# Attention scores of two units in two row groups, weighted sums of two units interleaved, PSUM divided anew

## The chip, the cores and the metric

The kernel runs on one core of a Trainium2 chip. The metric is the device time of one execution of the whole program in microseconds (us). A core has TensorE (matmuls, written PE in the profile, its weight loads PEld), VectorE (DVE), ScalarE (ACT), GpSimd (POOL) and SyncE (SP, which issues DMAs here). Each engine takes its own instructions in order; they wait for each other through semaphores. TensorE writes its results to PSUM, which has 8 banks of 512 float32 columns on 128 partitions.

## What is computed

The reference passes an image batch x of shape (4, 16, 512, 512) through four layers: window attention with an MLP, a pair of 3x3 convolutions with a residual, ten steps of a curvature flow, and a second pair of convolutions. Only the first layer is touched by the change. Its core, for windows of 8x8 pixels (64 tokens), 16 channels, 2 heads of 8 channels:

```python
x = x + depthwise_conv3x3(x, pos_w) + pos_b
win = windows_of_8x8(x @ color1.T * alpha1 + beta1)      # (B * 4096, 64, 16)
q, k, v = split(win @ qkv_w.T + qkv_b)                   # per head 8 channels
attn = softmax((q * 8 ** -0.5) @ k.T)                    # 64 x 64 per window and head
out = (attn @ v) @ proj_w.T + proj_b
x = x + out
x = x + gelu((x @ color2.T * alpha2 + beta2) @ fc1_w.T + fc1_b) @ fc2_w.T + fc2_b
```

## The kernel before

The layer works on 64 strips of 8 image rows (`STRIPS`). The 128 partitions hold 8 groups of 16 channels: 4 images times 2 halves of the width. A strip then has 32 windows per group (`WIN`), taken four at a time in 8 quads (`QUADS`). Within a quad there are four units, one for each pair of groups (gp = 0 to 3, partitions 32 gp to 32 gp + 31), so a strip has 32 units (`UNITS`), and a unit covers four windows (j = 0 to 3) of two groups and two heads.

On each engine the order of a strip is written out by hand. TensorE (lines 208 to 335) goes through the units: `values` (v for the next quad, once a quad), `scores` of unit u+2, `turn` of unit u (four transposes of the exponentials), `weighted` of unit u-1 (eight matmuls onto the output bank), and, once a quad, `sums` (row sums of the exponentials onto the same bank). VectorE (`shifted`) takes the row maximum of a unit's scores and subtracts it; between units it works on the position convolution of the next strip, one of nine taps (`pos`) behind every third unit, and once a quad divides the outputs by the row sums (`divided`). ScalarE takes the exponential, copies the transposed tiles out of PSUM (`turned`), copies v (`fill_v`) and inverts the row sums by a logarithm and an exponential (`inverse`). Behind the units comes the strip's tail: projection, q and k of the next strip (`project_qk`, `fill_q` on ScalarE, `fill_k` on VectorE), 16 hidden matmuls with gelu, and 4 output blocks. POOL adds position sums and residuals; SP loads and stores.

The scores of a unit contract over all 128 partitions: `qz` holds q four times, once for each gp, with zeros in the 96 partitions of the other groups, so that one matmul with all 128 rows of `kz` yields the scores of two groups alone. ScalarE fills it with four instructions of 32 partitions for each of four chunks of a strip.

PSUM's banks: scores in 0 and 1, transposes in 2 and 3, outputs with row sums in 4 and 5, v in 6 and 7; the tail goes round through 6, 7, 2, 3 (`tail_bank`). Every float32 matmul of the program stands in the profile as two matmul records and two weight loads.

Of the kernel before, what the change touches and what calls it, by code (L numbers as in the profile page):

```python
# [12 lines left out]
ACT = mybir.ActivationFunctionType  # L13
# [16 lines left out]
TOK = WS * WS  # L30
# [4 lines left out]
WIN = GW // WS  # L35
STRIPS = H // WS
QUADS = WIN // 4
UNITS = QUADS * 4
CH = 4
VSLOT = 48  # L40
VECS = ["alpha1", "beta1", "alpha2", "beta2", "pos_b", "proj_b", "fc2_b", "q_b", "k_b", "v_b", "fc1_b"]
# [3 lines left out]
def layer0(nc, es, src, dst, vecs, color1, color2, qkv, proj, fc1, fc2, consts, tag="l0"):  # L45
# [3 lines left out]
    def sb(name, shape, dt=F32):  # L49
        return es.enter_context(nc.sbuf_tensor(f"{tag}_{name}", shape, dt))  # L50

    def sem(name):
# [5 lines left out]
    blk = {n: sb(f"blk_{n}", s) for n, s in (("color1", [128, 128]), ("color2", [128, 128]), ("qkv", [128, 3, 128]),  # L58
                                             ("proj", [128, 128]), ("fc1", [128, GROUPS * HID]),
                                             ("fc2", [128, 32]))}  # L60
    wqkv = sb("wqkv", [128, 3, 128])
    whid = sb("whid", [128, GROUPS * HID])
    bias = sb("bias", [128, 9])
# [2 lines left out]
    acc = sb("acc", [128, WS, GW])  # L66

    xs = [sb(f"xs{b}", [128, WIN, TOK]) for b in range(2)]
    qz = sb("qz", [128, 4, WIN, TOK])
    kz = sb("kz", [128, 4, WIN, TOK])  # L70
    pr = [sb(f"pr{b}", [128, 8, TOK]) for b in range(4)]
    top = sb("top", [128, 4, 8])
    pt = [sb(f"pt{b}", [128, 8, TOK]) for b in range(8)]
    inv = [sb(f"inv{b}", [128, 4 * TOK]) for b in range(2)]
    vz = [sb(f"vz{b}", [128, 4, GROUPS, VSLOT]) for b in range(2)]
# [3 lines left out]
    out = sb("out", [128, WS, GW + 2])  # L79
    zeros = sb("zeros", [128, C * B * WP // 128])  # L80
    ps = es.enter_context(nc.psum_tensor(f"{tag}_ps", [128, 8, 512], F32))
    s_bank, t_bank, o_bank, x_bank = (lambda n: n % 2), (lambda n: 2 + n % 2), (lambda n: 4 + n % 2), \
        (lambda n: 6 + n % 2)

    zeroed, w_in, border = sem("zeroed"), sem("w_in"), sem("border")
    color_done, fold_mm, folded, bias_mm, biased = (sem(n) for n in ("color_done", "fold_mm", "folded", "bias_mm",
# [9 lines left out]
    SCALE = HD ** -0.5  # L96
# [4 lines left out]
    def need(engine, semaphore, value):  # L101

        if not isinstance(value, int) or value > 0:
            engine.wait_ge(semaphore, value)

    def flat(t):
        return t.rearrange("p a b -> p (a b)")
# [18 lines left out]
    TAIL += [("hid", m) for m in range(12, 16)] + [("out", 2), ("out", 3)]  # L126

    def tail_bank(kind, n):
        return (6, 7, 2, 3)[TAIL.index((kind, n)) % 4]

    def released(engine, use, i):

        kind, n = use
        s, v = {"v": (v_done, i * 16 + (2 * n + 2)), "proj": (x1_done, i * CH + (n + 1)),
                "q": (q_done, i * 16 + (16 + 4 * n + 4)), "k": (k_done, i * 16 + (16 + 4 * n + 4)),
                "hid": (gelu_done, i * 16 + (n + 1)), "out": (mlp_done, i * CH + (n + 1))}[kind]
        need(engine, s, v)

    ZEROED = [*blk.values(), qz, kz, *vz, out, zeros]

    block = es.enter_context(nc.Block())

# [48 lines left out]
    def _(pe):  # L191
# [26 lines left out]
        def values(i, q, b):  # L218

            if q == 0:  # L220
                need(pe, q_done, i * 16 + 16)
                need(pe, k_done, i * 16 + 16)
            if q < 2:
                released(pe, TAIL[q - 4], i - 1)
            else:
                released(pe, ("v", q - 2), i)
            for j in range(4):
                w = q * 4 + j
                for h in range(HEADS):
                    mm = nc.tensor.matmul(ps[h * TOK:(h + 1) * TOK, x_bank(q), j * 128:(j + 1) * 128],  # L230
                                          xs[b][:, w, :], wqkv[:, 2, :], start=True, stop=True)
            mm.then_inc(v_mm, 1)

        def scores(i, u):

            need(pe, sub_done, i * UNITS + (u - 1))
            q, gp = divmod(u, 4)
            for j in range(4):
                w = q * 4 + j
                mm = nc.tensor.matmul(ps[(j % 2) * TOK:(j % 2 + 1) * TOK, s_bank(u), (j // 2) * 256:(j // 2 + 1) * 256],  # L240
                                      qz[:, gp, w, :], kz[:, :, w, :], start=True, stop=True)
            mm.then_inc(s_mm, 1)

        def turn(i, u):


            if u < 2:
                released(pe, TAIL[u - 2], i - 1)
            else:
                need(pe, pt_done, i * UNITS + (u - 1))  # L250
            pe.wait_ge(exp_done, i * UNITS + (u + 1))
            for n in range(4):
                mm = nc.tensor.transpose(ps[:, t_bank(u), n * 128:(n + 1) * 128],  # L253
                                         pr[u % 4][:, 2 * n:2 * n + 2, :].rearrange("p a t -> p (a t)"), ident)
            mm.then_inc(t_mm, 1)

        def weighted(i, u):

            q, gp = divmod(u, 4)
            if gp == 0:  # L260
                need(pe, o_done, i * QUADS + (q - 1))
            pe.wait_ge(v_done, i * 16 + (2 * q + 2))
            pe.wait_ge(pt_done, i * UNITS + (u + 1))
            for j in range(4):
                w = q * 4 + j
                for gs in range(2):
                    v0 = C * (1 - gs)
                    col = (j // 2 * 2 + gs) * 2 + j % 2
                    mm = nc.tensor.matmul(ps[gp * 32:(gp + 1) * 32, o_bank(q), j * TOK:(j + 1) * TOK],  # L269
                                          vz[q % 2][:, j, 2 * gp + gs, v0:v0 + 32], pt[u % 8][:, col, :],  # L270
                                          start=gs == 0, stop=gs == 1)
            mm.then_inc(pv_mm, 1)

        def sums(i, q):

            for gs in range(2):
                for gp in range(4):
                    e = pt[(4 * q + gp) % 8][:].rearrange("p (a s b) t -> p s a (b t)", a=2, s=2)[:, gs]
                    mm = nc.tensor.matmul(ps[gp * 32:(gp + 1) * 32, o_bank(q), 256:512].rearrange(
                                              "p (a t) -> p a t", a=2),  # L280
                                          summer[:, gs, :], e, start=gs == 0, stop=gs == 1)
            mm.then_inc(sum_mm, 1)

        def strip(i, b, more):
            values(i, 0, b)
            scores(i, 0)
            scores(i, 1)
            for u in range(UNITS):
                if u % 4 == 0 and u // 4 + 1 < QUADS:
                    values(i, u // 4 + 1, b)  # L290
                if u + 2 < UNITS:
                    scores(i, u + 2)
                turn(i, u)
                if u:
                    weighted(i, u - 1)
                    if u % 4 == 0:
                        sums(i, u // 4 - 1)
            weighted(i, UNITS - 1)
            sums(i, QUADS - 1)
            for n in range(CH):  # L300
                pe.wait_ge(o_done, i * QUADS + 2 * n + 2)
                if n < 2:
                    released(pe, ("v", QUADS - 2 + n), i)
                else:
                    pe.wait_ge(pt_done, i * UNITS + (UNITS - 3 + n))
                nc.tensor.matmul(ps[:, tail_bank("proj", n), :], blk["proj"][:], chunk(att, n), start=True, stop=True
                                 ).then_inc(proj_mm, 1)
            if more:
                project_qk(i + 1, 1 - b)
            tail = TAIL if more else [use for use in TAIL if use[0] not in ("q", "k")]  # L310
            for k in range(3 * CH if more else CH, len(tail)):
                kind, n = tail[k]
                released(pe, tail[k - 4], i)
                if kind == "hid":
                    pe.wait_ge(x1_done, i * CH + (n // 4 + 1))
                    nc.tensor.matmul(ps[:, tail_bank(kind, n), :], whid[:, (n % 4) * 128:(n % 4 + 1) * 128],
                                     chunk(x1, n // 4), start=True, stop=True).then_inc(hid_mm, 1)
                else:
                    pe.wait_ge(gelu_done, i * 16 + (4 * n + 4))
                    for m in range(4):  # L320
                        mm = nc.tensor.matmul(ps[32 * m:32 * m + 32, tail_bank(kind, n), :], blk["fc2"][:],
                                              hid[n % 2][:, m, :], start=True, stop=True)
                    mm.then_inc(out_mm, 1)
# [9 lines left out]
    def _(act):  # L333
        def fill_q(i, n):

            need(act, s_mm, i * UNITS)
            act.wait_ge(qk_mm, i * 8 + (2 * n + 1))
            for gp in range(4):
                r = slice(32 * gp, 32 * gp + 32)
                nc.scalar.activation(  # L340
                    flat(qz[r, gp, 8 * n:8 * n + 8, :]), ps[r, tail_bank("q", n), :],
                    ACT.Identity, bias=bias[r, 0:1], scale=SCALE).then_inc(q_done, 1)

        def fill_v(i, q):
            need(act, pv_mm, i * UNITS + (4 * q - 4))
# [1059 lines left out]
```

## Time and profile before

| | |
|---|---|
| runs of the kernel | 37307.34 us, median of 3 (37305.64 to 37313.83) |
| profiled execution | 37304.08 us, its span 37302.3 us |
| TensorE busy | 33074.8 us, 89% of the span |
| VectorE busy | 27860.4 us, 75% |
| ScalarE busy | 26203.0 us, 70% |
| POOL busy | 3862.8 us, 10% |
| granted TensorE clock, mean | 0.949 |

The first layer fills the first 8,500 us of the span; the convolutions and the flow follow. Busy time is the time in which an instruction of the engine is recorded as running; records of matmuls overlap, since they are pipelined, so that the distance from one block of matmuls to the next says more than the length of a record. The granted clock is the share of full speed (2.4 GHz) that TensorE was given; 0.5 is 1.2 GHz.

### The profile page before, as it was taken

What the parts mean: (1) busy time and instruction counts of PE and PEld (TensorE: products, weight loads), DVE (VectorE), ACT (ScalarE), POOL (GpSimd) and SP (SyncE); (2) the same over time, 40 slices, a digit from 0 to 9 for tenths busy, and PEclk for the clock granted to TensorE, in tenths of its full rate; (3) what the DMA queues carried; (4) which work ended last, traced back from release to release, by engine and by line L of the source; (5) the groups of instructions that cost most, each with busy time, mean ns of one, the idle gap of its engine ahead of it and who ended that gap; (6) DMA issues with size and microseconds to landing.
All of it is one profiled execution on the core that took longest, in us unless ns stands there. A gap on an engine that the chain in (4) does not pass through costs nothing. (4 is left out here: it accounts for less than half of the span.)

```text
span 37302.3 us, 503229 instructions
## 1 busy us (share of the span) xinstructions
PE 33074.8 (89%) x184242; PEld 24703.3 (66%) x184242; DVE 27860.4 (75%) x21612; ACT 26203.0 (70%) x21895; POOL 3862.8 (10%) x3524
## 2 busy tenths in 40 slices
PE   8999999999988888888888888888888888888888
PEld 5666666556676766767676676766767676676765
DVE  5666666662588888888888888888888888888844
ACT  5555555554287877878787787877878787787842
POOL 0000000000011111111111111111111111111100
PEclk9999999999999999999999999999999999999999
DMA  1111111115866666666666666666666666666668
GB/s 20 20 20 20 20 20 21 20 18 180 249 118 121 118 122 123 118 122 117 123 117 124 123 117 123 117 122 124 118 121 118 121 118 123 123 117 123 117 191 258
DMA packets 1105290, 4012.31 MB, mean 108 GB/s; under 512 B 99648, under 2 KB 597952, under 8 KB 763840
## 3 DMA queue, kind: packets, MB, share of 16 engines
q0 software_dynamic: 706560, 2849.55, 40.0%
q1 hardware_dynamic: 359200, 877.37, 9.1%
q10 hardware_dynamic: 38272, 269.24, 2.5%
q8 instruction: 713, 11.68, 0.1%
q14 instruction: 545, 4.46, 0.0%
HBM read 719.58 MB, written 405.28 MB: 30 GB/s over the span
## 5 line engine op out<-in xcount | busy, mean ns | idle before, releaser
L1041 PE MATMUL l_ps<-l_hi,l_mats 128*128 128x510 f32 x46240 | 13195.8, 400 | 3556.2 <-ACT l_d_uyy L1070 2110.2
L1041 PE MATMUL l_ps<-l_lo,l_mats 128*128 128x510 f32 x46240 | 13065.6, 397 | 0.0
L1041 PEld LDWEIGHTS l_ps<-l_hi,l_mats 128*128 128x128 f32 x46240 | 8804.6, 192 | 5827.3 <-ACT l_d_uyy L1070 2230.0
L1041 PEld LDWEIGHTS l_ps<-l_lo,l_mats 128*128 128x128 f32 x46240 | 8820.3, 191 | 2047.2
L500 DVE TENSOR_REDUCE l_top<-l_ps 128x8 f32<-128x512 f32 x2048 | 1407.9, 687 | 2695.8 <-PE l_ps L240 2695.3
L1252 DVE SCALAR_TENSOR_TENSOR l_d_uxx<-l_d_uxx,l_scl,l_d_uy 128x2040 f32<-128x2040 f32 (+1 forms) x800 | 1618.0, 2022 | 1876.2 <-DMA l_d_uxx<-l_uxy 1757.5
L1092 ACT ACTIVATE l_d_uy<-l_g,l_cst 128x2040 f32<-128x2040 f32 (+1 forms) x800 | 1396.5, 1746 | 2282.2 <-DVE l_g L1208 2282.2
L358 ACT ACTIVATE l_pt<-l_ps 128x512 f32<-128x512 f32 x2048 | 1220.4, 596 | 1831.8 <-PE l_ps L253 1828.6
L269 PE MATMUL l_ps<-l_pt,l_vz 128*32 128x64 f32 x32768 | 2196.6, 220 | 0.0
L240 PE MATMUL l_ps<-l_kz,l_qz 128*64 128x256 f32 x16384 | 2195.2, 390 | 0.0
L1178 POOL DMA_DIRECT2D l_u<-l_d_uxx x800 | 966.2, 1208 | 11114.4 <-DVE l_d_uxx L812 10017.9
L269 PEld LDWEIGHTS l_ps<-l_pt,l_vz 128*32 128x32 f32 x32768 | 1876.2, 110 | 332.7 <-issue 331.7
L385 ACT ACTIVATE l_pr<-l_pr 128x512 f32<-128x512 f32 x2048 | 1283.2, 627 | 844.3 <-DVE l_pr L503 833.1
L1084 ACT ACTIVATE l_uy<-l_d_uy 128x2040 f32<-128x2040 f32 (+1 forms) x800 | 1320.9, 1651 | 788.1 <-DMA l_d_ux<-l_uy 773.5
L1070 ACT ACTIVATE l_d_uxy<-l_ps 128x2040 f32<-128x2040 f32 (+1 forms) x800 | 1287.4, 1609 | 659.9 <-PE l_ps L1041 658.6
L1261 DVE SCALAR_TENSOR_TENSOR l_d_ux<-l_d_ux,l_scl,l_g 128x2040 f32<-128x2040 f32 (+1 forms) x800 | 1618.1, 2023 | 157.6 <-DMA l_d_ux<-l_uy 124.0
L1057 ACT ACTIVATE l_hi<-l_u 128x2056 fp32r<-128x2056 f32 (+1 forms) x800 | 1324.3, 1655 | 577.6 <-DMA l_u<-planes 554.5
L1207 DVE TENSOR_TENSOR l_d_ux<-l_d_ux,l_d_uy 128x2040 f32<-128x2040 f32 (+1 forms) x800 | 1566.7, 1958 | 164.9 <-ACT l_uy L1084 164.9
L1228 DVE SCALAR_TENSOR_TENSOR l_uy<-l_uy,l_d_uxx 128x2040 f32<-128x2040 f32 (+1 forms) x800 | 1572.3, 1965 | 109.9 <-DVE l_g L1208 24.1
L1200 DVE TENSOR_TENSOR l_lo<-l_u,l_hi 128x2056 fp32r<-128x2056 f32 (+1 forms) x800 | 1578.3, 1973 | 54.0 <-ACT l_hi L1057 53.1
L503 DVE TENSOR_TENSOR l_pr<-l_ps,l_top 128x512 f32<-128x512 f32 x2048 | 1416.7, 692 | 212.8
L1236 DVE SCALAR_TENSOR_TENSOR l_d_uxx<-l_d_uxx,l_d_uyy 128x2040 f32<-128x2040 f32 (+1 forms) x800 | 1572.6, 1966 | 0.6
(169 smaller groups left out, 52294.6 us busy)
## 6 DMA issues: line engine op xcount, KB each, us to landing
l_uy<-l_ux POOLq DMA_DIRECT2D x640, 1024.0 KB, 7.5
l_d_uxx<-l_uxy POOLq DMA_DIRECT2D x640, 1024.0 KB, 10.0
l_d_ux<-l_uy POOLq DMA_DIRECT2D x640, 1024.0 KB, 9.4
l_u<-l_d_uxx POOLq DMA_DIRECT2D x640, 1020.0 KB, 8.0
l1a_in<-planes SPq DMA_DIRECT2D x85, 1028.0 KB, 4.8
l1b_in<-planes SPq DMA_DIRECT2D x85, 1028.0 KB, 10.5
l3a_in<-planes SPq DMA_DIRECT2D x85, 1028.0 KB, 4.8
l3b_in<-planes SPq DMA_DIRECT2D x85, 1028.0 KB, 11.0
```

The lines of the kernel that those rows point to most:

```text
L240: mm = nc.tensor.matmul(ps[(j % 2) * TOK:(j % 2 + 1) * TOK, s_bank(u), (j // 2) * 256:(j // 2 + 1) * 256], qz[:, gp, w, :], kz[:, :, w, :] ...
L269: mm = nc.tensor.matmul(ps[gp * 32:(gp + 1) * 32, o_bank(q), j * TOK:(j + 1) * TOK], vz[q % 2][:, j, 2 * gp + gs, v0:v0 + 32], pt[u % 8][: ...
L500: nc.vector.tensor_reduce(t, s, AX_X, ALU.max, negate=True).then_inc(mx_done, 1)
L503: nc.vector.tensor_tensor(pr[u % 4][:], s, t.unsqueeze(2).to_broadcast([128, 8, TOK]), ALU.add).then_inc(sub_done, 1)
L1041: mm = nc.tensor.matmul(psum[:, banks(k, o).start + j, 0:NW], mats[:, int(k == STRIP_KIND), index[vert, f / div], :], part[b][:, j, 2 + x: ...
L1092: nc.scalar.activation(dk, gg, ACT.Square, bias=one).then_inc(act_done, 1)
L1200: nc.vector.tensor_tensor(lo[slot[k]][:], u[k][:], hi[slot[k]][:].bitcast(F32), ALU.subtract).then_inc(lo_done, 1)
L1207: nc.vector.tensor_tensor(ux, ux, uy, ALU.mult).then_inc(product, 1)
L1228: nc.vector.scalar_tensor_tensor(out=y2, in0=y2, scalar=1.0, in1=uxx, op0=ALU.add, op1=ALU.mult).then_inc(dve_done, 1)
L1236: nc.vector.scalar_tensor_tensor(out=uxx, in0=uxx, scalar=-1.0, in1=uyy, op0=ALU.mult, op1=ALU.mult).then_inc(dve_done, 1)
L1252: nc.vector.scalar_tensor_tensor(out=uxx, in0=uxx, scalar=scl[:, 6:7], in1=uy, op0=ALU.mult, op1=ALU.mult).then_inc(dve_done, 1)
L1261: nc.vector.scalar_tensor_tensor(out=ux, in0=ux, scalar=scl[:, 7:8], in1=gg, op0=ALU.mult, op1=ALU.mult).then_inc(dve_done, 1)
```

## The change

Scores of two units, a pair, are issued in one loop: each matmul contracts over the 32 partitions of its own gp, so the two units of a pair use two different row groups of the array, and their matmuls alternate. `qz` becomes `qt`, q once, without zeros, which ScalarE fills with one instruction a chunk. The weighted sums of a pair are issued in one loop as well, alternating between the two units' 32-column groups. TensorE's loop runs over 16 pairs: values, scores of the next pair, two turns, weighted sums of the pair before, sums. PSUM: scores in banks 0 to 3, transposes in 4 and 5, outputs in 6 alone, v in 7 alone; the tail goes round through 7, 4, 5, 6. The waits follow the new banks; the order of the other engines' instructions is unchanged.

```diff
+PAIRS = UNITS // 2
-    qz = sb("qz", [128, 4, WIN, TOK])
+    qt = sb("qt", [128, WIN, TOK])
-    s_bank, t_bank, o_bank, x_bank = (lambda n: n % 2), (lambda n: 2 + n % 2), (lambda n: 4 + n % 2), \
-        (lambda n: 6 + n % 2)
+    s_bank, t_bank, o_bank, x_bank = (lambda n: n % 4), (lambda n: 4 + n % 2), (lambda n: 6), (lambda n: 7)
-        return (6, 7, 2, 3)[TAIL.index((kind, n)) % 4]
+        return (7, 4, 5, 6)[TAIL.index((kind, n)) % 4]
-    ZEROED = [*blk.values(), qz, kz, *vz, out, zeros]
+    ZEROED = [*blk.values(), kz, *vz, out, zeros]
         def values(i, q, b):
...
-            if q < 2:
-                released(pe, TAIL[q - 4], i - 1)
+            if q == 0:
+                released(pe, TAIL[-4], i - 1)
             else:
-                released(pe, ("v", q - 2), i)
+                released(pe, ("v", q - 1), i)
-        def scores(i, u):
+        def scores(i, p):
-            need(pe, sub_done, i * UNITS + (u - 1))
+            need(pe, sub_done, i * UNITS + (2 * p - 2))
             for j in range(4):
-                w = q * 4 + j
-                mm = nc.tensor.matmul(ps[(j % 2) * TOK:(j % 2 + 1) * TOK, s_bank(u), (j // 2) * 256:(j // 2 + 1) * 256],
-                                      qz[:, gp, w, :], kz[:, :, w, :], start=True, stop=True)
-            mm.then_inc(s_mm, 1)
+                for u in (2 * p, 2 * p + 1):
+                    q, gp = divmod(u, 4)
+                    w, r = q * 4 + j, slice(32 * gp, 32 * gp + 32)
+                    mm = nc.tensor.matmul(
+                        ps[(j % 2) * TOK:(j % 2 + 1) * TOK, s_bank(u), (j // 2) * 256:(j // 2 + 1) * 256],
+                        qt[r, w, :], kz[r, :, w, :], start=True, stop=True)
+                    if j == 3:
+                        mm.then_inc(s_mm, 1)
-        def weighted(i, u):
+        def weighted(i, p):
-            if gp == 0:
-                need(pe, o_done, i * QUADS + (q - 1))
+            q, half = divmod(p, 2)
+            if half == 0:
+                if q:
+                    pe.wait_ge(o_done, i * QUADS + q)
+                else:
+                    released(pe, TAIL[-1], i - 1)
             pe.wait_ge(v_done, i * 16 + (2 * q + 2))
-            pe.wait_ge(pt_done, i * UNITS + (u + 1))
+            pe.wait_ge(pt_done, i * UNITS + (2 * p + 2))
             for j in range(4):
                 for gs in range(2):
...
-                    mm = nc.tensor.matmul(ps[gp * 32:(gp + 1) * 32, o_bank(q), j * TOK:(j + 1) * TOK],
-                                          vz[q % 2][:, j, 2 * gp + gs, v0:v0 + 32], pt[u % 8][:, col, :],
-                                          start=gs == 0, stop=gs == 1)
-            mm.then_inc(pv_mm, 1)
+                    for gp in (2 * half, 2 * half + 1):
+                        mm = nc.tensor.matmul(ps[gp * 32:(gp + 1) * 32, o_bank(q), j * TOK:(j + 1) * TOK],
+                                              vz[q % 2][:, j, 2 * gp + gs, v0:v0 + 32], pt[(4 * q + gp) % 8][:, col, :],
+                                              start=gs == 0, stop=gs == 1)
+                        if j == 3 and gs == 1:
+                            mm.then_inc(pv_mm, 1)
         def strip(i, b, more):
             values(i, 0, b)
             scores(i, 0)
-            scores(i, 1)
-            for u in range(UNITS):
-                if u % 4 == 0 and u // 4 + 1 < QUADS:
-                    values(i, u // 4 + 1, b)
-                if u + 2 < UNITS:
-                    scores(i, u + 2)
-                turn(i, u)
-                if u:
-                    weighted(i, u - 1)
-                    if u % 4 == 0:
-                        sums(i, u // 4 - 1)
-            weighted(i, UNITS - 1)
+            for p in range(PAIRS):
+                if p % 2 == 0 and p // 2 + 1 < QUADS:
+                    values(i, p // 2 + 1, b)
+                if p + 1 < PAIRS:
+                    scores(i, p + 1)
+                turn(i, 2 * p)
+                turn(i, 2 * p + 1)
+                if p:
+                    weighted(i, p - 1)
+                    if p % 2 == 0:
+                        sums(i, p // 2 - 1)
+            weighted(i, PAIRS - 1)
             sums(i, QUADS - 1)
         def fill_q(i, n):
-            for gp in range(4):
-                r = slice(32 * gp, 32 * gp + 32)
-                nc.scalar.activation(
-                    flat(qz[r, gp, 8 * n:8 * n + 8, :]), ps[r, tail_bank("q", n), :],
-                    ACT.Identity, bias=bias[r, 0:1], scale=SCALE).then_inc(q_done, 1)
+            nc.scalar.activation(flat(qt[:, 8 * n:8 * n + 8, :]), ps[:, tail_bank("q", n), :],
+                                 ACT.Identity, bias=bias[:, 0:1], scale=SCALE).then_inc(q_done, 1)
```

## Rows read from the trace of the kernel before

**Rows 1.** Busy time by stretch, first layer: start:end, length, engines, granted clock, DMA.

```profile
3000.00:4000.00 1000.00, 970.44 (x9505) 603.93 (x9503) 604.11 (x764) 577.62 (x1015) 65.40 (x38) 1.00 0.13 19
```

**Rows 2.** List of waits, 2000 to 4000 us: total us, times, longest.

```profile
DVE l_top L500 <- PE l_ps L240: 641.2, 276, 24.0
```

**Rows 3.** Timeline of TensorE over one quad: start us, busy us, instruction, records.

```profile
3072.09 0.91 PE L269 MATMUL l_ps<-l_pt,l_vz 128*32 128x64 f32 x13
...
3073.96 1.08 PE L240 MATMUL l_ps<-l_kz,l_qz 128*64 128x256 f32 x8
3074.97 0.66 PE L253 MATMUL l_ps<-l_cst,l_pr 128*128 128x128 f32 x4
3075.56 1.08 PE L269 MATMUL l_ps<-l_pt,l_vz 128*32 128x64 f32 x16
3076.57 1.08 PE L240 MATMUL l_ps<-l_kz,l_qz 128*64 128x256 f32 x8
...
3081.80 1.09 PE L230 MATMUL l_ps<-l_wqkv,l_xs 128*64 128x128 f32 x16
3082.72 1.03 PE L240 MATMUL l_ps<-l_kz,l_qz 128*64 128x256 f32 x8
...
3084.27 0.91 PE L269 MATMUL l_ps<-l_pt,l_vz 128*32 128x64 f32 x13
```

**Rows 4.** Timeline of VectorE in the same quad.

```profile
3075.09 0.69 DVE L500 TENSOR_REDUCE l_top<-l_ps 128x8 f32<-128x512 f32 x1 [1.99 <-PE l_ps L240]
...
3076.49 2.34 DVE L482 SCALAR_TENSOR_TENSOR l_acc<-l_xt,l_vec,l_acc 128x2048 f32<-128x2048 f32 x1
3078.75 0.68 DVE L500 TENSOR_REDUCE l_top<-l_ps 128x8 f32<-128x512 f32 x1
...
3080.15 0.41 DVE L511 TENSOR_TENSOR l_att<-l_ps,l_inv 128x256 f32<-128x256 f32 x1
3080.48 0.68 DVE L500 TENSOR_REDUCE l_top<-l_ps 128x8 f32<-128x512 f32 x1
```

**Rows 5.** Timeline of all engines at a strip's head.

```profile
3007.87 1.09 PE L230 MATMUL l_ps<-l_wqkv,l_xs 128*64 128x128 f32 x16
...
3009.88 0.69 DVE L500 TENSOR_REDUCE l_top<-l_ps 128x8 f32<-128x512 f32 x1 [17.74 <-PE l_ps L240]
3010.01 0.78 ACT L349 ACTIVATE l_vz<-l_ps 64x256 f32<-64x256 f32 x2
...
3010.67 0.69 DVE L503 TENSOR_TENSOR l_pr<-l_ps,l_top 128x512 f32<-128x512 f32 x1
...
3011.40 0.63 ACT L385 ACTIVATE l_pr<-l_pr 128x512 f32<-128x512 f32 x1 [0.61 <-DVE l_pr L503]
```

**Rows 6.** Timeline at the end of the same strip's attention.

```profile
3099.66 0.38 ACT L366 ACTIVATE l_inv<-l_ps 128x256 f32<-128x256 f32 x1
...
3100.39 0.61 ACT L385 ACTIVATE l_pr<-l_pr 128x512 f32<-128x512 f32 x1
...
3104.95 3.70 PE L306 MATMUL l_ps<-l_att,l_blk_proj 128*128 128x512 f32 x8
3105.12 0.38 ACT L366 ACTIVATE l_inv<-l_ps 128x256 f32<-128x256 f32 x1 [2.16 <-PE l_ps L279]
```

**Rows 7.** Timeline of the strip's tail, three engines.

```profile
3109.55 11.24 ACT L340 ACTIVATE l_qz<-l_ps,l_bias 32x512 f32<-32x512 f32 x16 [3.60 <-PE l_ps L215]
...
3110.41 11.59 DVE L491 TENSOR_SCALAR l_kz<-l_ps,l_cst,l_bias 128x512 f32<-128x512 f32 x16 [0.97 <-PE l_ps L215]
...
3126.54 1.06 PE L321 MATMUL l_ps<-l_hid,l_blk_fc 128*32 128x512 f32 x8
```

**Rows 8.** Timeline of the program's start.

```profile
3.94 6.88 DVE L447 MEMSET l_qz<- 128x8192 f32 x1 [1.66 <-issue]
```

**Rows 9.** Timeline of weight loads in the tail.

```profile
3005.94 0.16 PEld L321 LDWEIGHTS l_ps<-l_hid,l_blk_fc 128*32 128x32 f32 x8 [0.76 <-ACT l_hid L401]
```

**Rows 10.** Timeline of TensorE behind two idle stretches.

```profile
499.78 1.98 PE L230 MATMUL l_ps<-l_wqkv,l_xs 128*64 128x128 f32 x16 [4.59 <-issue]
501.54 3.15 PE L240 MATMUL l_ps<-l_kz,l_qz 128*64 128x256 f32 x16
...
9379.49 0.90 PE L646 MATMUL l1b_ps<-l1b_hi,l1b_w_hi 128*96 128x512 f32 x3 [1.69 <-issue]
```

More of the change, by code:

```diff
@@ L134, in released @@
         s, v = {"v": (v_done, i * 16 + (2 * n + 2)), "proj": (x1_done, i * CH + (n + 1)),
-                "q": (q_done, i * 16 + (16 + 4 * n + 4)), "k": (k_done, i * 16 + (16 + 4 * n + 4)),
+                "q": (q_done, i * CH + (CH + n + 1)), "k": (k_done, i * 16 + (16 + 4 * n + 4)),
                 "hid": (gelu_done, i * 16 + (n + 1)), "out": (mlp_done, i * CH + (n + 1))}[kind]
         need(engine, s, v)
-    ZEROED = [*blk.values(), qz, kz, *vz, out, zeros]
+    ZEROED = [*blk.values(), kz, *vz, out, zeros]
     block = es.enter_context(nc.Block())
@@ L220, in values @@
             if q == 0:
-                need(pe, q_done, i * 16 + 16)
+                need(pe, q_done, i * CH + CH)
                 need(pe, k_done, i * 16 + 16)
-            if q < 2:
-                released(pe, TAIL[q - 4], i - 1)
+            if q == 0:
+                released(pe, TAIL[-4], i - 1)
             else:
-                released(pe, ("v", q - 2), i)
+                released(pe, ("v", q - 1), i)
             for j in range(4):
@@ L232, in values @@
             mm.then_inc(v_mm, 1)
-        def scores(i, u):
-            need(pe, sub_done, i * UNITS + (u - 1))
-            q, gp = divmod(u, 4)
+        def scores(i, p):
+            need(pe, sub_done, i * UNITS + (2 * p - 2))
             for j in range(4):
-                w = q * 4 + j
-                mm = nc.tensor.matmul(ps[(j % 2) * TOK:(j % 2 + 1) * TOK, s_bank(u), (j // 2) * 256:(j // 2 + 1) * 256],
-                                      qz[:, gp, w, :], kz[:, :, w, :], start=True, stop=True)
-            mm.then_inc(s_mm, 1)
+                for u in (2 * p, 2 * p + 1):
[6 more added lines that the diff above has]
+                        mm.then_inc(s_mm, 1)
         def turn(i, u):
             if u < 2:
-                released(pe, TAIL[u - 2], i - 1)
+                released(pe, TAIL[u - 3], i - 1)
             else:
@@ L255, in turn @@
             mm.then_inc(t_mm, 1)
-        def weighted(i, u):
-            q, gp = divmod(u, 4)
-            if gp == 0:
-                need(pe, o_done, i * QUADS + (q - 1))
+        def weighted(i, p):
[5 more added lines that the diff above has]
+                    released(pe, TAIL[-1], i - 1)
             pe.wait_ge(v_done, i * 16 + (2 * q + 2))
-            pe.wait_ge(pt_done, i * UNITS + (u + 1))
+            pe.wait_ge(pt_done, i * UNITS + (2 * p + 2))
             for j in range(4):
-                w = q * 4 + j
                 for gs in range(2):
@@ L301, in strip @@
                 pe.wait_ge(o_done, i * QUADS + 2 * n + 2)
[L302 to L305, printed above, removed]
+                if n == 0:
+                    released(pe, ("v", QUADS - 1), i)
+                elif n < 3:
+                    pe.wait_ge(pt_done, i * UNITS + (UNITS - 2 + n))
                 nc.tensor.matmul(ps[:, tail_bank("proj", n), :], blk["proj"][:], chunk(att, n), start=True, stop=True
```

## The prediction

> **What bounds the kernel now.** I read the granted clock and busy time by stretch first, to see which engine fills the attention layer: TensorE is busy 970 of 1000 us at a granted clock of 1.00, VectorE 604, ScalarE 578 [rows 1]. Then the list of waits, to see who waits: VectorE waited 641 us in 2,000 us for the scores of line 240 [rows 2]; no TensorE matmul of the attention loop stands high in it. Then the timeline of TensorE over one quad (four units), for what a block costs from its start to the start of the next [rows 3]. Weighted sums (16 records of 64 columns, one column group after another's turn) take 1.01 us (3075.56 to 3076.57 is where the next scores start, and scores take as long: 3073.96 to 3074.97). Transposes (4 records of 128 columns) take 0.59. So 1024 column steps cost 1.01 us and 512 cost 0.59: 0.00083 us a step and 0.16 us for each change of block shape. Scores are 8 records of 256 columns, 2048 steps, and also take 1.01: their two column groups (j even and odd) run abreast. Weighted sums and row sums together take 1.87 (3072.09 to 3073.96), which is 2 x 1024 steps and one change: the four column groups of the row sums run four abreast. A quad takes 12.18 us (3072.09 to 3084.27), all of it TensorE blocks end to end. A strip's attention runs from 3007.87 to 3104.95, 97.08 us [rows 5, 6], 64 strips.
>
> VectorE's work per unit is 1.40 us (reduce 3078.75 to the next step at 3080.15), a position tap adds 2.26 (3076.49 to 3078.75), the division 0.33 [rows 4]. So a faster TensorE soon meets other limits.
>
> **The change part by part.** *Scores.* A pair is 16 records of 256 columns. If the two row groups run abreast as the column groups do, that is 4 abreast, 1024 steps, 1.01 us where two blocks took 2.02. No run of a row group stands in this trace; the bounds are two abreast (2048 steps, 1.86 us) and none (4096 steps, 3.55 us). I take four abreast, because the nearest row, the row sums, keeps four independent tiles going at once. *Weighted sums.* A pair is 32 records of 64 columns in two column groups: 1.01 where two took 2.02, between that and 1.86 if they don't overlap. *Transposes* of a pair follow each other: 1.01 for 1.17. *Values* lose their shared shape with the scores: 1.01 for 0.92 (3081.80 to 3082.72). Per quad TensorE then needs 2 x 1.01 (scores) + 2 x 1.01 (turns) + 1.01 + 1.87 (weighted, sums) + 1.01 = 7.93 us for 12.18.
>
> It doesn't get that time. VectorE alone needs 4 x 1.40 + 0.33 + 4/3 x 2.26 = 8.9 us in a quad with taps. And the new division of PSUM ties the engines in a ring. There is one bank for the outputs (6), so `weighted` of the first pair of quad q waits (o_done) until VectorE has divided quad q-1; and VectorE comes to that division only behind `shifted` of unit 4q+4, the first unit of quad q+1. Queued behind this wait on TensorE are `values` of quad q+2 and the scores of units 4q+6 and 4q+7, and VectorE waits for those. I follow the ring from one such `weighted` to that of the next quad. Latencies: scores start to reduce start 1.13 (3073.96 to 3075.09) [rows 3, 4]; VectorE's second step to ScalarE's exponential 0.73 (3010.67 to 3011.40) [rows 5]; the exponential to the transpose about 0.70 (0.63 of it the instruction); division to release 0.41 + 0.04, estimated from its row.
> - Through VectorE: weighted 1.01, values 1.01, scores to reduce 1.13, two units 2.80, a tap 2.26, a third unit 1.40, division 0.45: **10.06 us**.
> - Where the tap (one in three units) falls behind the third unit: weighted 1.01, values 1.01, scores 1.01, two turns 1.01, weighted and sums 1.87, next scores to reduce 1.13, unit 1.40, tap 2.26, division 0.45: **11.15 us**.
>
> Taps stand at every third unit and a quad has four, so the second comes once in three quads: 10.42 on average for 12.18. A strip: its head up to the first such `weighted` is 2.01 to the first reduce (3007.87 to 3009.88) [rows 5], three units 4.20 with the short first tap 1.25 and a reduce 0.79, 0.25 because the second `values` now waits for ScalarE's copy of the first (its one bank; it starts at 3010.01), 0.73, 0.70, turn 0.59, then weighted, values, scores, turns 4.04, weighted and sums 1.87, 1.13 + 1.40 + 2.26 + 0.45: 21.67. Five rounds, 4 x 10.06 + 11.15 = 51.39. The end: weighted, scores, turns 3.03, weighted and sums 1.87, 0.17 to ScalarE's logarithm (3104.95 to 3105.12), 0.73 for the inverse (3099.66 to 3100.39) [rows 6], exponential 0.70, turn 0.59, last weighted 1.01, weighted and sums 1.87: 9.97. Together **83.0 us for 97.1**, 14.05 x 64 = 899 us less.
>
> *q in one instruction.* Twelve of 16 ScalarE instructions of a strip's 11.24 us go, about 8.4 us. This is worth nothing: VectorE's k fill takes 11.59 us from 3110.41 to 3122.0 [rows 7], and the fourth hidden matmul (behind the fourth k bank) can't start earlier; the output block then starts 5 matmuls later, at about 3126.4 for 3126.54. I put it at 0.1 us a strip, 6 in all. If the k fill were gone too, TensorE would lose only its waits there, some 2 us a strip. *The zeroing of qz* (6.88 us and 1.66 before it [rows 8]) stands ahead of all loads: 8.5 us, once. `qt` needs none, being written whole. *Loads and stores* of strips keep their order on SP's queue; the last tap stands behind unit 26 of 32, before and after, so POOL's sum and the next load move with the strip. Layers 1 to 3 are untouched.
>
> Sum, against the profiled execution's 37304.1: 37304.1 - 899 - 6 - 8.5 = 36,390.6; the runs' median is 3.2 higher, 36,394. I add a few us for the clock (below): **36,400 us**.
>
> One rule speaks against the interleaved weighted sums. The 16 records of a weighted block stand 63 ns apart, those of `values` 58 ns [rows 3], and a pair of weighted sums in 0.85 us needs 27 ns. The Trainium skill, "TensorE: Matmul & The Clock Gate", section "Wait — 56ns, not 53.3ns?", says that with hardware decode off each MATMUL costs about 62 ns of issue, and that starts are never closer than about 25 ns. By the first figure 32 records take 1.98 us and the pair gains nothing; by the second 0.80 and it gains all. The trace: eight weight loads of line 321 are over in 0.16 us [rows 9], so bursts issue far faster than 62 ns; the steps alone explain 63. So I keep 1.01, and give the other its chance as a rival.
>
> The same page, section "Part 3: Packing small matmuls — row/col tiling", gives 3.07 times for four row groups. As an estimate from it, two would give 1.53 and a score pair 1.32 us; the total would be some 36,610. No row here shows it; the sum keeps 1.01.
>
> **The rivals.**
> - *Row groups don't run abreast* (only the column groups do): scores 1.86, 0.85 more. The rounds become 10.91, twice, and 11.15 + 1.70 = 12.85: 11.56 a quad, 8 x 1.14 = 9.1 us a strip more, 583: **36,980**. For it: nothing in this trace shows two row groups at once, and each float32 matmul is two records on the same tile. Against: row sums have the same two records and go four abreast.
> - *Weighted pairs don't overlap*: 1.86 again, the same increments, **36,980**. For it: the issue of many short records. Against: rows 9.
> - *Slower: alternating row groups break the overlap that the column groups have.* The order is (j0,u0), (j0,u1), (j1,u0), so each matmul changes the row group. If a change lets nothing run beside it, 4096 steps, 3.55 us a pair for 2.02. TensorE's path then rules: 11.15 - 2.26 + 2 x 2.54 = 13.97, and 16.23 with the tap: 14.7 a quad for 12.18, 20 us a strip: **38,600**. It decides from a score pair of about 2.3 us. For it: a change of shape costs 0.16 us in these rows. Against: a change of column group costs none.
> - *The clock falls in the new waits.* Each round leaves TensorE idle about 2 us, in one or two waits. After 4.59 us idle at the loop's edge `values` took 1.98 us for 1.09, half speed (1.2 GHz for 2.4), and the two score blocks behind them 3.15 for about 2.1: 1.9 us for one fall; after 1.69 us idle in a later layer the matmuls kept their pace (0.90 for three) [rows 10]. One fall a quad would cost up to 15 us a strip, 970: up to **37,370**; one in six quads, 36,560.
>
> **How the numbers follow.** Forecast 0.64, with its own range 36,250 to 36,650 (latencies of the ring 10% shorter or longer, the 1.32 us, a few falls of the clock). Row groups not abreast 0.10; weighted not overlapping 0.08; the clock 0.06; slower 0.12. A measurement tells 0.2%, 75 us, from no change. Faster takes the first three and most of the clock's: 0.86; same 0.02; slower 0.12. The range for 8 in 10 runs from 36,230 to 37,060: it takes in both cases at 36,980 and leaves out the slower case, a bad clock, and a little below.
>
> **What would show it.** Right: score blocks of 16 records in about 1.0 us with four starts close together; weighted pairs in 1.0; a quad of 10.4 us; TensorE busy some 75% in this layer, idle before `weighted` with VectorE's division (line of `divided`) as releaser; VectorE's wait for scores shrunk; granted clock 1.00. Wrong: score blocks of 1.9 or 3.5 us, the clock at 0.5 inside attention, or TensorE still without waits. I would also be wrong if the ring is looser than I drew it: then a quad goes down to VectorE's 8.9 us and the total to about 35,900.

## The result and the profile after

The changed kernel takes 36,913.0 us (median of 4 runs, 36,902.1 to 36,923.1) against 37,310.6: the ratio is 0.9893, 95% interval 0.9879 to 0.9908. It is faster, by 398 us or 1.1%, where some 907 were forecast. The time lies 513 us above the predicted one, inside the wide range (36,230 to 37,060) and outside the forecast's own (36,250 to 36,650).

The page of the changed kernel: engine totals, then busy time and granted clock in 40 slices.

```profile
PE 31714.1 (86%) x184242; PEld 23807.2 (64%) x184242; DVE 27804.2 (75%) x21611; ACT 25623.6 (69%) x21127; POOL 3885.1 (11%) x3524
...
PE   7888888889888888888888888888888888888888
...
PEclk9999899899999999999999999999999999999999
```

Nothing in these lines points to a cause; the rows by stretch do. The next fence has busy time by stretch, 1,000 to 7,000 us, then four consecutive quads of one strip (columns as in [rows 1]).

```profile
1000.00:7000.00 6000.00, 5083.45 (x59196) 3115.06 (x59191) 3754.58 (x4810) 3206.37 (x5805) 419.80 (x236) 0.90 0.15 21
...
3129.36:3140.60 11.24, 8.30 (x145) 5.82 (x144) 10.24 (x13) 7.02 (x14) 0.00 (x0) 1.00 0.01 1
3140.60:3152.26 11.66, 9.85 (x144) 7.11 (x145) 7.84 (x11) 5.26 (x11) 0.00 (x0) 0.85 0.01 2
3152.26:3162.36 10.10, 8.71 (x144) 6.08 (x144) 7.84 (x11) 6.13 (x13) 0.00 (x0) 0.95 0.01 2
3162.36:3174.70 12.34, 9.41 (x145) 6.84 (x144) 10.19 (x12) 6.67 (x14) 0.00 (x0) 0.90 0.02 3
```

The granted clock of the layer is 0.90 where it was 1.00 [rows 1]. The first quad, at 1.00, takes 11.24 us and the third, at 0.95 with a fall at its very end, 10.10: the two rounds of the ring as drawn (11.15 and 10.06). The second is a round of 10.1 that took 11.66 at 0.85, the fourth one of 11.25 that took 12.34 at 0.90. TensorE's timeline from the first weighted pair of the first of these quads to that of the third shows where:

```profile
3129.36 1.09 PE L275 MATMUL l_ps<-l_pt,l_vz 128*32 128x64 f32 x32
3130.37 1.09 PE L230 MATMUL l_ps<-l_wqkv,l_xs 128*64 128x128 f32 x16
3131.40 1.09 PE L241 MATMUL l_ps<-l_kz,l_qt 32*64 32x256 f32 x16
3132.42 1.09 PE L256 MATMUL l_ps<-l_cst,l_pr 128*128 128x128 f32 x8
...
3135.32 1.09 PE L241 MATMUL l_ps<-l_kz,l_qt 32*64 32x256 f32 x16
3136.35 0.66 PE L256 MATMUL l_ps<-l_cst,l_pr 128*128 128x128 f32 x4
3137.96 0.66 PE L256 MATMUL l_ps<-l_cst,l_pr 128*128 128x128 f32 x4 [0.95 <-ACT l_pr L389]
3140.60 1.68 PE L275 MATMUL l_ps<-l_pt,l_vz 128*32 128x64 f32 x32 [1.99 <-DVE l_att L515]
3142.22 1.98 PE L230 MATMUL l_ps<-l_wqkv,l_xs 128*64 128x128 f32 x16
...
3152.26 1.09 PE L275 MATMUL l_ps<-l_pt,l_vz 128*32 128x64 f32 x32 [0.78 <-DVE l_att L515]
```

A score pair (L241, 32 rows) takes 1.02 us from its start to the next block, a weighted pair (L275) 1.01, as forecast: 16 records of two row groups and two column groups run four abreast, and 32 short records of two column groups two abreast. Behind the two waits, 0.95 us for the exponential and 1.99 for VectorE's division, weighted sums and values run at half speed: 1.62 us (3140.60 to 3142.22) and 1.98 for 1.09. That is what loop edges alone did before [rows 10], and it now happens 4.5 times a strip on average. By the record of the granted clock, all 271 falls that come more than 3 us into a strip's attention begin within a wait of 0.8 to 2.0 us or at most 1.2 us behind one.

Over 64 strips, from the first values to the projection, attention takes 91.5 us (97.4 before, 97.1 away from loop edges), 23.8 of them at half clock, as the trace's record of the granted clock gives it. A round runs from a quad's first weighted pair to the next quad's; the head is what stands ahead of the first such pair (the prediction's head took in the first round too). Without a fall they take: head 10.57, then 11.25, 10.10, 10.10, 11.25, 10.10, 10.10, and the end 2.73; the round ahead of the end takes 7.60 without a fall in a run below, and hardly ever escapes one here. Sum 83.8 us, where 83.0 were forecast.

### The profile page after: what moved, and what is told of

Its sections match the earlier page's. It is cut to its first block and busy times, and to the rows that moved or that the text cites. A ratio compares the mean times of both kernels' runs of the same rounds, so it can differ in the third digit from the quotient of the medians.

```text
span 36921.2 us, 499698 instructions
## 1 busy us (share of the span) xinstructions
PE 31714.1 (86%) x184242; PEld 23807.2 (64%) x184242; DVE 27804.2 (75%) x21611; ACT 25623.6 (69%) x21127; POOL 3885.1 (11%) x3524
## 5 line engine op out<-in xcount | busy, mean ns | idle before, releaser
L256 PE MATMUL l_ps<-l_cst,l_pr 128*128 128x128 f32 x8192 | 1365.3, 304 | 562.7 <-ACT l_pr L389 558.4
L256 PEld LDWEIGHTS l_ps<-l_cst,l_pr 128*128 128x128 f32 x8192 | 954.5, 151 | 1125.2 <-ACT l_pr L389 857.6
L275 PE MATMUL l_ps<-l_pt,l_vz 128*32 128x64 f32 x32768 | 1312.0, 244 | 344.2 <-DVE l_att L515 343.7
```

## The experiments

Three theories are set against each other. Theory A: the clock falls because TensorE idles in the ring's waits, and this costs the missing 7.7 us a strip. Rivals: B, the ring is longer than drawn and the clock costs little; C, the clock falls because of what TensorE works on, 32-row and 32-column blocks, idle or not. All ratios are to the kernel before; "half" is us at half clock in a strip's attention, "waits" TensorE's waits for the exponential and the division from 1,000 to 7,000 us (their two rows, or three where filling matmuls have a line of their own), "clock" that of the same stretch. What a strip takes without falls is added up, here and below, from the rounds in which the record of the granted clock has no fall.

| kernel | us | ratio (95%) | attention | half | waits | clock |
|---|---|---|---|---|---|---|
| before | | 1 | 97.4 | 0.6 | | 1.00 |
| changed | 36,913 | 0.9893 (0.9879 to 0.9908) | 91.5 | 23.8 | 674 | 0.90 |
| filled, 128 rows | 36,689 | 0.9835 (0.9818 to 0.9851) | 87.9 | 5.5 | 177 | 0.98 |
| filled, 32 rows | 37,082 | 0.9941 (0.9924 to 0.9957) | 94.0 | 17.3 | 124 | 0.93 |
| half the filling, not in the head | 36,737 | 0.9845 (0.9829 to 0.9861) | 88.6 | 12.5 | 425 | 0.95 |
| half the scores, 128 rows | 36,718 | 0.9841 (0.9825 to 0.9858) | 88.3 | 14.3 | 767 | 0.94 |
| scores over 128 rows | 37,118 | 0.9949 (0.9933 to 0.9966) | 94.6 | 8.9 | 504 | 0.97 |
| weighted sums serial | 37,289 | 0.9993 (0.9984 to 1.0003) | 97.0 | 16.9 | 542 | 0.93 |
| both undone | 37,728 | 1.0108 (1.0091 to 1.0125) | 104.0 | 7.0 | 428 | 0.98 |
| early division | 36,355 | 0.9745 (0.9729 to 0.9761) | 82.7 | 13.1 | 485 | 0.94 |
| early division, 128 rows | 36,523 | 0.9788 (0.9772 to 0.9804) | 85.1 | 2.3 | 218 | 0.99 |
| early division, one matmul in two turns | 36,348 | 0.9743 (0.9727 to 0.9759) | 82.4 | 8.2 | 329 | 0.96 |
| early division, one matmul in one turn | 36,280 | 0.9720 (0.9703 to 0.9736) | 81.3 | 9.9 | 373 | 0.96 |

**Filling the waits with 128-row matmuls.**

```diff
             pe.wait_ge(exp_done, i * UNITS + (u + 1))
+            for n in range(4 if u % 4 >= 2 else 0):
+                nc.tensor.matmul(ps[:, t_bank(u), n * 128:(n + 1) * 128],
+                                 pr[u % 4][:, 2 * n:2 * n + 2, :].rearrange("p a t -> p (a t)"), ident,
+                                 start=True, stop=True)
```

> The two waits of TensorE ahead of each quad's first weighted pair are filled: in the turns of units 4q+2 and 4q+3, behind the wait for the exponential, four plain 128-row matmuls write the same bank as the four transposes that follow. They lie in time in which TensorE waited (1.0 and 0.8 to 1.9 us), so the ring of waits doesn't grow. Theory A (the granted clock falls because TensorE idles in the ring's new waits, and the falls cost about 7.4 us a strip): mean clock in the attention layer from 0.91 to 0.98 or more, attention 91.5 to about 84 us a strip, total about 36,440. Theory B (the ring is longer than drawn, and the clock costs little because TensorE isn't the bound): clock up, time within 60 us of 36,913. Theory C (the clock falls because the 32-row and 32-column blocks use little of the array, idle or not): some rise of the clock, since full-array work is added; total 36,440 to 36,700.

36,689 us: 224 less, not 470. Behind the head there is no fall left, and the rounds are 11.25, 10.21, 10.57, 11.25, 10.17, 10.57 and 8.05: adding work makes the kernel faster. Two things were missed. In five rounds the filling doesn't fit whole (0.1 to 0.5 us more each), and in the head it costs 0.9 us, 2.5 us a strip in all; and the 5.5 us at half clock that remain lie in the head. B is out: the ring only got longer, the clock rose, and the time fell. A and C aren't told apart yet, since the filling ends the waits and adds work on all rows at once; 36,689 lies in the range that C gave.

**The same filling with 32 rows.**

```diff
-                                 pr[u % 4][:, 2 * n:2 * n + 2, :].rearrange("p a t -> p (a t)"), ident,
+                                 pr[u % 4][0:32, 2 * n:2 * n + 2, :].rearrange("p a t -> p (a t)"), ident[0:32, :],
```

> The same filling with matmuls of 32 rows in place of 128. Theory A (idle): as the run with 128 rows, total about 36,440 to 36,500 (each change of shape adds 0.16 us). Theory B: 36,913 within 60. Theory C (share of the array): the clock stays near 0.91 and the total near 36,900.

37,082 us, slower than without, and above C's 36,900 too. A strip without falls is 87.3 us for 83.8, so the filling costs 3.5 us, and the falls still cost 6.7 us for 7.7. Theory A alone is refuted. The two fillings side by side, TensorE's timeline in one quad, first with 32 rows (L256 the filling, L260 the transposes):

```profile
3066.92 1.09 PE L241 MATMUL l_ps<-l_kz,l_qt 32*64 32x256 f32 x16
3067.94 1.15 PE L256 MATMUL l_ps<-l_cst,l_pr 32*128 32x128 f32 x8
3069.02 0.66 PE L260 MATMUL l_ps<-l_cst,l_pr 128*128 128x128 f32 x4
3069.62 1.39 PE L256 MATMUL l_ps<-l_cst,l_pr 32*128 32x128 f32 x8
3070.95 1.11 PE L260 MATMUL l_ps<-l_cst,l_pr 128*128 128x128 f32 x4
3072.19 1.92 PE L279 MATMUL l_ps<-l_pt,l_vz 128*32 128x64 f32 x32
3074.04 1.98 PE L230 MATMUL l_ps<-l_wqkv,l_xs 128*64 128x128 f32 x16
```

and with 128 rows, a quad of another strip:

```profile
3056.97 1.09 PE L241 MATMUL l_ps<-l_kz,l_qt 32*64 32x256 f32 x16
3058.00 1.16 PE L256 MATMUL l_ps<-l_cst,l_pr 128*128 128x128 f32 x8
3058.99 0.60 PE L260 MATMUL l_ps<-l_cst,l_pr 128*128 128x128 f32 x4
3059.69 1.16 PE L256 MATMUL l_ps<-l_cst,l_pr 128*128 128x128 f32 x8
3060.68 0.60 PE L260 MATMUL l_ps<-l_cst,l_pr 128*128 128x128 f32 x4
3061.21 1.09 PE L279 MATMUL l_ps<-l_pt,l_vz 128*32 128x64 f32 x32
```

With 32 rows TensorE is busy without a gap from 3042.05 on, and yet the clock falls within the second filling (1.39 us for 1.15; then 1.92 and 1.98 for 1.09). More than 3 us into a strip's attention the clock falls 144 times in the 64 strips of this run and never in those of the run with 128 rows, although the longest wait of the two lines is 0.8 us here and 1.0 us there.

**Half the scores, with 128 rows, in blocks of the same length.** q is stored four times again, and the loop over windows is cut:

```diff
-            for j in range(4):
+            windows_here = 4 if isinstance(i, int) and i == 0 else 2
+            for j in range(windows_here):
...
-                        qt[r, w, :], kz[r, :, w, :], start=True, stop=True)
+                        qz[:, gp, w, :], kz[:, :, w, :], start=True, stop=True)
...
```

> Score blocks of the same length as the changed kernel's, about 1.03 us a pair, but of 128-row matmuls: q is stored four times with zeros again, and from the second strip on only windows 0 and 1 of the four of each quad get new scores (the other two keep old ones, so this part of the computation is left out). Waits and idle time stay as in the changed kernel. Theory A (idle alone): falls as there, 23.8 us at half clock a strip, total about 36,920. Theory C (rows of the score blocks): fewer falls, total 36,500 to 36,750. Theory B was already that the ring is longer than drawn: then 36,920 at any clock.

36,718 us, C's range, with waits of the length that the changed kernel has. These rows are the busy time by stretch and then TensorE's two longest waits:

```profile
1000.00:7000.00 6000.00, 5026.11 (x54356) 3095.19 (x54356) 3848.27 (x4939) 3671.43 (x6554) 433.67 (x245) 0.94 0.15 21
```

```profile
PE l_ps L257 <- ACT l_pr L392: 476.0, 467, 1.5
PE l_ps L276 <- DVE l_att L518: 291.0, 293, 2.0
```

767 us of waits in 6,000 at a clock of 0.94; the changed kernel has 674 and 0.90:

```profile
PE l_ps L256 <- ACT l_pr L389: 416.9, 383, 1.6
PE l_ps L275 <- DVE l_att L515: 257.5, 202, 2.0
```

So the rows of the score blocks matter at like waits (14.3 us at half clock for 23.8). They matter most in the head (1.6 us for 7.0); the falls are nearly as many as in the changed kernel (4.0 a strip for 4.5), where C expected fewer. Nor is all of the gain the clock's: the values share the shape of these scores again, and a strip without falls is 82.3 us for 83.8, which is about half of the 195 us. Without that half the time would lie above C's range, so the hit is in part luck. The 14.3 us that stay leave room for the waits, which early division (below) tests with the matmuls unchanged. A and C are each a part.

**Half the filling, none in the first quad** (`range(2 if u % 4 >= 2 and u >= 4 else 0)`).

> The changed kernel with half the filling: two 128-row matmuls (0.43 us) in each of the turns of units 4q+2 and 4q+3, and none in the first quad. By the rounds without a fall (10.10 and 11.25 us) the filling fits into the waits, so the ring stays as it is. Theory A or C (the clock's falls are what the ring was longer by): rounds 10.1 and 11.25 us with few falls, attention 84.5 to 87 us for 91.5, total 36,450 to 36,630. If half the filling leaves most falls: 36,750 to 36,900.

36,737 us, above the forecast: the third, fourth, sixth and seventh rounds are 10.11, 11.22, 10.11 and 7.61 without a fall, which confirms the ring to 0.1 us, but in the head, the first two rounds and the fifth the clock still falls (7.8, 2.3, 0.8 and 1.6 us at half clock). Of 24 us at half clock about 11 are gone, and 2.9 us a strip with them.

**Only the row groups undone; only the interleaving undone; both.** The first takes q four times as above, with `range(4)`. The second:

```diff
-            for j in range(4):
-                for gs in range(2):
-                    v0 = C * (1 - gs)
-                    col = (j // 2 * 2 + gs) * 2 + j % 2
-                    for gp in (2 * half, 2 * half + 1):
+            for gp in (2 * half, 2 * half + 1):
+                for j in range(4):
+                    for gs in range(2):
+                        v0 = C * (1 - gs)
+                        col = (j // 2 * 2 + gs) * 2 + j % 2
```

> Only the row groups are undone: scores contract over 128 partitions again from q stored four times with zeros, in the same order of pairs; the rest of the change stays. A score pair is then two abreast, 1.86 us in place of 1.03. By the ring without falls: 11.56 us a quad, attention about 93 us a strip. Theory A: TensorE idles 1.2 us less a quad, fewer falls, attention 93 to 96, total 37,000 to 37,200. Theory B: total 37,500 (0.85 us on each of the ring's score blocks on top of today's 91.5). Theory C: full rows bring the clock to 1.00 at the same idle.

> Only the interleaving of the weighted sums is undone: the two units of a pair follow each other, one column group at a time; scores stay in row groups. A weighted pair is then 1.86 us in place of 1.02. Without falls of the clock the ring is as long as with scores over 128 rows (11.56 us a quad, attention about 93 us), and TensorE waits as little. Theory A (idle alone brings the clock down): as that run, 37,050 to 37,200. Theory C (the 32-row score blocks weigh little for the clock, also where TensorE is busy): more falls than there (8.9 us at half clock a strip), attention 95 to 101, total 37,150 to 37,550.

> Both savings undone, scores over 128 rows and weighted sums one unit after the other; what stays of the change is the order by pairs and the new division of PSUM. By the ring: rounds of about 12.3 us, 14.6 with the tap, 13.1 on average for the 12.18 of the kernel before, few falls. If the ring is what the new PSUM division costs: slower than before, 37,650 to 37,900. If the ring costs nothing by itself: 37,300 within 60, since TensorE's blocks then need 11.3 us a quad.

37,118, 37,289 and 37,728 us. With 128-row scores TensorE waits up to 2.8 us for the division and the clock is 0.97: behind waits of that length full rows don't keep it up. All 102 falls more than 3 us into a strip's attention begin within a wait of 2.8 us or at most 1.5 us behind it. With serial weighted sums and 32-row scores its waits are no longer than in the changed kernel, at 0.93, and the time lies in C's range, not in A's; of the 8.0 us at half clock between the two runs 6.0 lie in the head. The rounds without falls were forecast as 10.91 and 12.85 for one block of 1.86 us, and are 10.81 and 12.85 in the first of these runs. Both undone, the kernel is 1.1% slower than before, in the forecast range: order and PSUM division alone cost 408 us, falls of the clock included, and the two savings are paid from there. TensorE's timeline from one quad of that run:

```profile
3032.99 1.40 PE L256 MATMUL l_ps<-l_cst,l_pr 128*128 128x128 f32 x8
3037.19 3.10 PE L275 MATMUL l_ps<-l_pt,l_vz 128*32 128x64 f32 x32 [2.80 <-DVE l_att L517]
3040.22 1.34 PE L230 MATMUL l_ps<-l_wqkv,l_xs 128*64 128x128 f32 x16
```

TensorE waits 2.80 us for the division although its blocks need some 11 us of the 12.2 that a quad took before: the wait is the one output bank's, not a lack of work.

**The ring loosened.** The division goes ahead of the next unit's scores, the inverse one unit earlier:

```diff
+                if u % 4 == 3 and u > 4:
+                    divided(i, u // 4 - 1)
                 if u + 1 < UNITS:
                     shifted(i, u + 1)
                 if more and u % 3 == 1 and u // 3 < 9:
                     pos(i + 1, u // 3)
-                if u % 4 == 3 and u > 4:
-                    divided(i, u // 4 - 1)
...
-                if u % 4 == 2 and u > 4:
+                if u % 4 == 1 and u > 4:
                     inverse(i, u // 4 - 1)
```

> The ring is loosened, nothing is added: VectorE divides a quad ahead of the next unit's scores in place of behind them, and ScalarE inverts the row sums one unit earlier. By the drawn ring without falls of the clock a strip's attention goes from 83 to about 78.4 us. Theory A: 300 us less for the ring and falls fewer, since waits are shorter: total 36,300 to 36,550. Theory B (time is set by latencies elsewhere in the ring): under 150 us less. Theory C: 300 less and the clock unchanged at about 0.91, total about 36,600.

36,355 us, 1.5% less than the changed kernel by the two ratios. Rounds without a fall are 9.14 to 9.70, their sum with head and end 78.4 us; 13.1 us at half clock remain and make it 82.7. TensorE has no wait for the division left. The matmuls are those of the changed kernel and only the waits are shorter (485 us for 674), so this run shows the waits' part: 13.1 us at half clock for 23.8. Of the 558 us some 346 are the ring's (5.4 us a strip); the rest are falls that no longer come.

> Early division and inverse together with scores over 128 rows: score pairs 1.86 us, TensorE needs 9.5 us a quad, about what VectorE needs in a quad with taps, so it hardly waits. Attention 80 to 84 us a strip, clock near 1.00 by theories A and C alike, total 36,200 to 36,450 against 36,355 for early division with row groups. If row groups are what brings the clock down, this version equals or beats it though its scores take nearly twice as long.

36,523 us, above the forecast. The clock is 0.99, but rounds are 9.9 to 10.3, so the row groups stay worth their clock, by 0.4%; the hope that full rows would equal them fails.

> Early division and inverse with row groups, and one 128-row filling matmul (0.21 us) ahead of the transposes in the turns of units 4q+2 and 4q+3, where TensorE waits 0.35 to 0.5 us. If falls get rarer: 36,150 to 36,320. If one matmul is too little: 36,355 within 40. If it isn't hidden: up to 36,570 (8 x 0.43 x 64 = 220 us more).

> Early division and inverse with row groups, one 128-row filling matmul in the turn of unit 4q+2 alone, none in the first quad. If falls get rarer at no cost of the ring: 36,200 to 36,320; if the fill costs what it saves, as with two: 36,350 within 40.

36,348 and 36,280 us. One matmul in two turns takes away 5 us at half clock and lengthens rounds by 0.27 us (9.14 to 9.41, 9.63 to 9.90): a draw. In one turn it fits into the wait and leaves the rounds at 9.14, 9.70 and 9.63. That is the fastest version measured, 0.9720 of the kernel before; its interval just touches that of early division alone (0.9703 to 0.9736 and 0.9729 to 0.9761). By stretch:

```profile
1000.00:7000.00 6000.00, 5340.23 (x65060) 3224.84 (x65062) 4071.75 (x5233) 3480.15 (x6329) 459.63 (x260) 0.96 0.16 22
```

## Why the prediction was wrong, by its own steps

- *Scores 1.01, weighted 1.01.* Right: 1.02 and 1.01. Row groups run abreast as column groups do, also with two records for each float32 matmul, and the issue of short records doesn't hold a weighted pair up: its 32 records in 1.01 us are 32 ns apart. So the 62 ns of the Trainium skill's "TensorE: Matmul & The Clock Gate" (section "Wait — 56ns, not 53.3ns?") doesn't bind here. Nor does a score pair take 1.32 us, the estimate from "Part 3: Packing small matmuls — row/col tiling" of the Trainium skill's same page. Undone, row groups cost 0.56% of the time and the interleaving 1.0%, differences of the ratios.
- *The ring.* Right: 10.10 and 11.25 us for 10.06 and 11.15, with the division as releaser. A strip without falls is 83.8 us for 83.0, which is 51 us of the total.
- *q's fill and the start.* Right: ScalarE's four q fills of 0.69 us end long before VectorE's k fill of 11.59 us, and the first output block starts 21.59 us behind the projection as before (0.1 less was forecast). The first values start 8.9 us earlier, for 8.5. The tail after:

```profile
3212.01 0.69 ACT L345 ACTIVATE l_qt<-l_ps,l_bias 128x512 f32<-128x512 f32 x1 [3.60 <-PE l_ps L215]
3212.88 11.59 DVE L495 TENSOR_SCALAR l_kz<-l_ps,l_cst,l_bias 128x512 f32<-128x512 f32 x16 [0.97 <-PE l_ps L215]
...
3229.01 1.06 PE L328 MATMUL l_ps<-l_hid,l_blk_fc 128*32 128x512 f32 x8
```

- *"I add a few us for the clock."* This is the step that failed. The falls cost 91.5 - 83.8 = 7.7 us a strip, 493 us, nearly all of the 513 that were missed; with the ring's 51, and less the 18 us that loop edges already cost before (97.4 for the 97.1 from which the sum started), that is 526, and the rest, 13 us less, lies outside the attention loop and in the difference of runs. The mechanism stood among the rivals with a price of 1.9 us a fall; 4.5 falls a strip times 1.9 are 8.6, close to the 7.7 that came. But it had a chance of 0.06, and the sum took next to nothing for it. The one row that the prediction set against it, 1.69 us idle and no fall [rows 10], doesn't carry over: it is one wait between blocks of 128 rows and 96 columns in another layer. In the attention loop waits of 0.8 to 2.0 us were enough, and like waits still were in the run with half the scores over 128 rows; why that one wait had no fall no run shows. Of the signs named for being right, the blocks and the division as releaser came; the clock of 1.00 and a TensorE busy 75% didn't (0.90 and 85%). That the time lies inside the wide range is luck: its upper part stood there for blocks that don't overlap, which isn't what happened.
- *What stays open.* That both the waits and the rows of the blocks bring the clock down is shown: early division shortens the waits of the same matmuls, the half scores change the rows at like waits. The rows weigh most in the head of a strip: it is at half clock for 5.5 to 7.8 us on average in the eight kernels with 32-row scores and for 0.6 to 1.6 us in the four with 128-row scores, behind the same idle stretch of some 3 us at every second strip's loop edge. How the two add up isn't shown. Whether the 32-column blocks of the weighted sums weigh like 32-row ones wasn't tried by itself.

## What to carry to other kernels

When a change makes a fully busy TensorE wait, price the clock with the waits: a strip here lost 7.7 of the 13.3 us that its ring gave. Filling a wait with full-row matmuls can win more than it costs (224 us net in one run, though 2.5 us a strip of it didn't fit into the waits); the same filling with 32 rows lost 169 us. And where buffers are taken from one use for another, follow the wait of the single buffer around all engines: moving the division in VectorE's order and the inverse in ScalarE's was worth 1.5%, more than either packing of matmuls (0.56% and 1.0%).

## What the runs showed of the hardware that was not expected

- The granted clock can fall, and stay at half, while TensorE is busy without a gap: in the run filled with 32-row matmuls it fell some 28 us after the last gap, where behind the head of a strip no fall came with 128-row matmuls in the same places.
- How long the clock stays down behind an idle stretch went with the rows of the blocks that follow: behind the same loop edges of some 3 us the head of a strip had 7.0 us at half clock on average with 32-row scores and 1.6 us with 128-row scores in blocks of the same length.
- The granted clock fell behind waits of 1 to 2 us in this layer, which was at half clock for 23.8 of 91.5 us a strip; with like waits and 128-row scores it was for 14.3 of 88.3.
